# Segment sums as two single-pass products, small products set between those of the convolution, and a round that opens with the convolution

**Profiler page.** One profiled execution on the slowest core, in us unless ns is written; L12 is line 12 of the kernel. 1 busy time (PEld: TensorE's weight loads), 2 busy tenths in 40 slices (PEclk: granted clock), 3 DMA queues, 4 the chain that ended last, 5 costly groups with the idle time before them and its releaser, 6 DMA issues.

```text
span 750.1 us, 11564 instructions
## 1 busy us (share of the span) xinstructions
PE 602.3 (80%) x3082; PEld 412.7 (55%) x3098; DVE 482.6 (64%) x1235; ACT 355.4 (47%) x655; POOL 364.2 (49%) x465
## 2 busy tenths in 40 slices
PE   3039587899789978988997998899669799999920
PEld 1026455576556656566674765577446566666610
DVE  3736847866795786778687667865945344444447
ACT  3534764575456357555634755443411345554500
POOL 4614436532832653283275328326433076667734
PEclk9559799789989989998997899899989899999975
DMA  7200000000000000000000000400010022222246
GB/s 207 51 0 1 29 1 4 26 1 1 22 9 1 0 30 1 1 22 8 1 4 25 2 1 21 177 1 23 29 37 1 15 77 79 69 77 76 61 153 188
DMA packets 33646, 28.78 MB, mean 38 GB/s; under 512 B 7855, under 2 KB 30769, under 8 KB 33344
## 3 DMA queue, kind: packets, MB, share of 16 engines
q1 hardware_dynamic: 28992, 19.14, 9.0%
q0 software_dynamic: 4608, 9.07, 3.7%
HBM read 16.97 MB, written 11.75 MB: 38 GB/s over the span
## 4 chain that ended last, share of the span: by engine, by line
PE 43%; DVE 31%; ACT 11%; issue 8%; POOL 5%; DMA 1%; DVEq 1%; POOLq 0%; ACTq 0%; SPq 0%
PE bank L456 8%; PE bank L739 7%; PE bank L506 4%; PE bank L388 4%; PE bank L756 3%; DVE front L926 3%; DVE x_all L1276 3%; PE bank L523 3%; PE bank L564 2%; PE bank L551 2%; DVE score L1169 2%; DVE mm_ L956 2%; ACT L1476 2%; PE bank L748 2%; ACT xn L1360 2%
## 5 line engine op out<-in xcount | busy, mean ns | idle before, releaser
L1678 POOL TENSOR_TENSOR seg<-adt,cst 128x512 f32<-128x512 f32 x64 | 69.0, 1084 | 82.7 <-PE bank L506 82.6
L506 PE MATMUL bank<-seg,cst 128*128 128x512 f32 x128 | 72.5, 650 | 16.5 <-POOL seg L1678 10.1
L1786 POOL DMA_INDIRECT pairs<-zs,to_row x72 | 71.5, 993 | 28.4 <-issue 26.6
L1469 ACT ACTIVATE bank<-bank 128x512 f32<-128x512 f32 x64 | 37.4, 584 | 88.3 <-PE bank L506 88.0
L456 PE MATMUL bank<-uT_hi,wc 128*128 128x512 f32 x256 | 75.0, 438 | 4.3 <-DVE w_in L948 3.8
L1773 POOL DMA_INDIRECT slots<-xr,slot x64 | 69.2, 1082 | 17.4 <-issue 16.5
L956 DVE TENSOR_TENSOR mm_<-bank,gm 128x512 f32<-128x512 f32 x64 | 44.0, 687 | 46.4 <-ACT bank L1469 46.4
L739 PE MATMUL bank<-work,xnT 128*128 x144 | 73.8, 594 | 0.0
L1234 DVE TENSOR_TENSOR xqr<-magic,bank 128x256 f32<-128x256 f32 x72 | 30.3, 421 | 61.8 <-ACT magic L1574 60.8
L456 PEld LDWEIGHTS bank<-uT_hi,wc 128*128 128x128 f32 x256 | 50.9, 204 | 20.8 <-issue 5.0
L523 PEld LDWEIGHTS bank<-mm_,xdt 128*64 128x64 f32 x512 | 27.7, 141 | 49.9 <-issue 49.9
(11 more groups left out here) (235 smaller groups left out, 1485.2 us busy)
## 6 DMA issues: line engine op xcount, KB each, us to landing
xe<-slots SPq DMA_DIRECT2D x72, 66.0 KB, 1.9
x_all<-in_x SPq DMA_DIRECT2D x8, 256.0 KB, 5.4
work<-in_w SPq DMA_DIRECT2D x1, 2048.0 KB, 7.7
wc<-pairs SPq DMA_DIRECT2D x4, 512.0 KB, 5.6
out<-x_all SPq DMA_DIRECT2D x8, 256.0 KB, 2.6
pairs<-zs,to_row POOLq DMA_INDIRECT x72, 2.4
slots<-xr,slot POOLq DMA_INDIRECT x64, 2.3
work<-in_w SPq DMA_DIRECT2D x1, 1024.0 KB, 9.8
```

Of the source, the lines that this page charges most:

```text
L506: nc.tensor.matmul(seg_ps[:], cst[:, (AFTER, BEFORE)[d], :], seg[:, u % 2, :, :], start=True, stop=True).then_inc(seg_mm, 1)
L1469: act(seg_ps[:], seg_ps[:], ACT.Exp).then_inc(dec_r, 1)
L1678: g.tensor_tensor(seg[:, u % 2, :, :], adt[n % 2][:, c, d * HEADS:(d + 1) * HEADS].unsqueeze(2).to_broadcast([P, HEADS, P]), cst[:, (UPTO, ...
L1786: g.indirect_dma_start(pairs_d, bass.IndirectOffsetOnAxis(ap=to_row[:, n, :], axis=0), ye[:, n, :], None, bounds_check=B * S * TOP - 1, oo ...
```

**Old kernel.**

| | kernel before |
|---|---|
| Median of 3 runs | 752.44 us |
| Profiled execution, its own time | 751.98 us |
| Its span in the trace | 750.1 us |
| PE (TensorE matmul) busy | 602.3 us, 80% |
| DVE (VectorE) busy | 482.6 us, 64% |
| ACT (ScalarE) busy | 355.4 us, 47% |
| POOL (GpSimd) busy | 364.2 us, 49% |
| Chain that ended last | PE 43%, DVE 31%, ACT 11%, issue 8%, POOL 5% |
| L506, segment matmuls, x128 records | 72.5 us, mean 650 ns |
| L1678, seg on POOL, x64 | 69.0 us, mean 1084 ns |
| L1469, exp of the segment sums on ACT, x64 | 37.4 us, mean 584 ns |

**Reference program.**

```python
# x: (8, 512, 128); per batch element, layer 0 then layer 1
xn = layernorm(x)
x = x + log_space_gated_scan(xn, W_f, W_i, W_h) + fp8_gemm(xn, kernel)
xn = layernorm(x)
x = x + mamba2(xn, ...) + top2_of_8_experts(xn, gate_w, w1, w3, w2)

# mamba2, in both directions, 4 heads of 64, state 128, chunks of 128:
zxbcdt = u @ in_proj_w.T                       # z, xBC, dt
xBC = silu(conv4(xBC) + conv_b)                # x (256), B and C of each direction (128 each)
dt = softplus(dt + dt_bias);  a = -exp(A_log) * dt
L = where(i >= j, exp(sum(a[j+1 .. i])), 0)    # the segment sums
Y = (C B^T * L) (x dt) + C states exp(cumsum(a))
y = shift(Y_fw) + shift(Y_bw) + skip terms
out = rmsnorm(y * silu(z)) @ out_proj_w.T
```

**Change tried.** The segment sum of a unit becomes two float32r products that accumulate in one bank: GpSimd writes the mask times the rounded rates (seg_hi), and ScalarE writes the mask times the rest of the rates (seg_lo) in four activations of 128x128, one per head. VectorE makes the rounded rates and the rest once per batch element. The products for the logits, the squares and the cumulative sums are issued one by one between the matmuls of a convolution group. A round begins with the convolution's group 0 in place of layer 0's first gate product, and the transposes of the layer norm come behind it. ScalarE copies the raw products of the last two groups out of PSUM (praw, which shares its buffer with nb), so that VectorE's taps no longer hold the PSUM banks. On VectorE, the rates and the scaled inputs come ahead of mx_finish and mx_neighbours; on ScalarE, groups 6 and 7 come ahead of mx_tapped.

```diff
             def mx_segments(n, u):            # TensorE
                 d = unit(u)[0]
                 pe.wait_ge(seg_r, 8 * n + u + 1)
                 pe.wait_ge(m_r, 8 * n + u)
-                nc.tensor.matmul(seg_ps[:], cst[:, (AFTER, BEFORE)[d], :], seg[:, u % 2, :, :],
-                                 start=True, stop=True).then_inc(seg_mm, 1)
+                nc.tensor.matmul(seg_ps[:], masks[:, d, :], seg_hi[:, u % 2, :, :], start=True, stop=False)
+                pe.wait_ge(rest_r, 8 * n + u + 1)
+                nc.tensor.matmul(seg_ps[:], masks[:, d, :], seg_lo[:, u % 2, :, :],
+                                 start=False, stop=True).then_inc(seg_mm, 1)
...
+            def mx_rests(n, u):               # ScalarE, behind mx_decay(n, u - 1)
+                d, c, _ = unit(u)
+                s.wait_ge(dt_v, 7 * n + 7)
+                s.wait_ge(seg_mm, 8 * n + u - 1)
+                for h in range(HEADS):
+                    one = act(seg_lo[:, u % 2, h, :], cst[:, (UPTO, FROM)[d], :], ACT.Copy,
+                              scale=adt_lo[n % 2][:, c, d * HEADS + h:d * HEADS + h + 1])
+                one.then_inc(rest_r, 1)
...
                     for k, one in enumerate(w):          # TensorE, mx_conv
                         mm = nc.tensor.matmul(ps[:], one, u[:, first + k:first + k + S],
                                               start=(part == 0 and k == 0), stop=(part == 2 and k == len(w) - 1))
-                mm.then_inc(cv_mm, 1)
+                        if part == 2 and k == len(w) - 1:
+                            mm.then_inc(cv_mm, 1)
+                        if between is not None:
+                            between(part * len(w) + k)
...
-                if l0:                                   # TensorE, round_
-                    l0_gates(l, 0)
+                if conv:
+                    mx_conv(c, 0, (lambda q: l0_logits(n, q)) if units else None)
+                if l0:
+                    l0_transpose(l)
                 if gate:
                     mx_shift(n - 1, STEPS - 1)
-                if conv:
-                    mx_conv(c, 0)
                 if units:
                     mx_unit(n, 0)
                     mx_segments(n, 1)
                 if l0:
-                    l0_gates(l, 1)
+                    l0_gates(l, 0)
                 if units:
                     mx_clear(n, 0)
                     mx_clear(n, 1)
                     mx_within(n, 0)
                 if l0:
+                    l0_gates(l, 1)
                     l0_gates(l, 2)
                 if conv:
-                    mx_conv(c, 1)
+                    mx_conv(c, 1, (lambda q: mx_squares(n - 1, q)) if gate else None)
...
-                if gate:
-                    mx_squares(n - 1)
...
-                    mx_conv(c, 4)
-                    mx_conv(c, 5)
-                    mx_sums(c)
+                    mx_conv(c, 4, lambda q: mx_sums(c, q))
+                    mx_conv(c, 5, lambda q: mx_sums(c, 3 + q))
...
-                if l0:
-                    l0_logits(l)
-                if n < B - 2:
-                    l0_transpose(l + 1)
...
-                v.wait_ge(seg_r, 8 * (n - 1))            # VectorE, mx_rates
                 v.tensor_tensor(adt[q][:], dt[q][:], a_neg[:].unsqueeze(1).to_broadcast([P, NT, 8]),
                                 ALU.mult).then_inc(dt_v, 1)
+                v.wait_ge(dt_v, 7 * n + 5)
+                v.wait_ge(seg_r, 8 * (n - 1))
+                v.tensor_copy(adt_hi[q][:], adt[q][:]).then_inc(dt_v, 1)
+                v.wait_ge(dt_v, 7 * n + 6)
+                v.wait_ge(rest_r, 8 * (n - 1))
+                v.tensor_tensor(adt_lo[q][:], adt[q][:], adt_hi[q][:].bitcast(F32), ALU.subtract).then_inc(dt_v, 1)
...
-                if gate:                                 # VectorE, round_
-                    mx_finish(n - 1)
-                if conv:
-                    mx_neighbours(c, 0)
-                    mx_neighbours(c, 1)
+                if conv:
                     mx_rates(c)
                     mx_inputs(c, 0)
                     mx_inputs(c, 1)
+                if gate:
+                    mx_finish(n - 1)
+                if conv:
+                    mx_neighbours(c, 0)
+                    mx_neighbours(c, 1)
...
+                s.wait_ge(nbs_r, 2 * n + 2)              # ScalarE, mx_tap
+                act(praw[:, q, :], ring_ps[q][:], ACT.Copy)
...
-                        v.scalar_tensor_tensor(rows[:, k:S], ring_ps[q][:, 0:S - k], tapc[:, q, TAPS - 1 - k:TAPS - k],
+                        v.scalar_tensor_tensor(rows[:, k:S], praw[:, q, 0:S - k], tapc[:, q, TAPS - 1 - k:TAPS - k],
...
+                    mx_conv(c, 6)                        # ScalarE, round_
+                    mx_conv(c, 7)
                     mx_tapped(c, 0)
                     mx_tapped(c, 1)
-                    mx_conv(c, 6)
-                    mx_conv(c, 7)
```

More of the change, by code:

```diff
@@ L175, in build @@
         gm = sb("gm", [P, 2, NT, P])
-        seg = sb("seg", [P, 2, HEADS, P])
+        seg_hi = sb("seg_hi", [P, 2, HEADS, P], F32R)
+        seg_lo = sb("seg_lo", [P, 2, HEADS, P], F32R)
+        masks = sb("masks", [P, 2, P], F32R)
+        adt_hi = [sb(f"adt_hi{q}", [P, NT, 2 * HEADS], F32R) for q in range(2)]
+        adt_lo = [sb(f"adt_lo{q}", [P, NT, 2 * HEADS]) for q in range(2)]
         mm_ = sb("mm_", [P, 2, HEADS, P])
@@ L181, in build @@
         nb = sb("nb", [P, CT, S])
+        praw = nb
         skip = [w_in[:, 0:CT * S].rearrange("p (c s) -> p c s", c=CT), sb("skip", [P, CT, S])]
@@ L255, in build @@
                              "tap_s", "tap_v"))
+        rest_r = sem("rest_r")
         seg_r, seg_mm, dec_r, m_r, xdd_r, yd_mm, st_mm, stp_r, st_r, yo_mm, yo_r, sh_mm = (
@@ L276, in build @@
                      4: [tm_mm, xdt_r, stp_r, acc_r],
-                     5: [dt_v],
+                     7: [dt_v],
                      6: [st_mm, st_r, yo_mm, yo_r, sh_mm, xdd_r, tap_v],
-                     8: [cv_mm, cv_r, seg_r, seg_mm, dec_r, m_r, yd_mm]}
+                     8: [cv_mm, cv_r, seg_r, rest_r, seg_mm, dec_r, m_r, yd_mm]}
         block = ctx.enter_context(nc.Block())
@@ L382, in l0_gates @@
                     pe.wait_ge(lg_r, l)
-                    pe.wait_ge(dt_v, 5 * l + 1)
+                    pe.wait_ge(dt_v, 7 * l + 1)
                 if g == 1:
@@ L418, in l0_u, with l0_logits, mx_conv @@
                 mm.then_inc(tr2, 1)
[L420 to L426, removed]
+            def l0_logits(l, j):
+                if j == 0:
+                    if l == 0:
+                        pe.wait_ge(ld_b, 16 * len(loads_b))
+                    pe.wait_ge(uT_r, l + 1)
+                    pe.wait_ge(x1_r, l + 1)
+                if j < NT:
                     mm = nc.tensor.matmul(l0b_ps[:, j * SMALL:(j + 1) * SMALL], uT[:, 3 + j * P:3 + (j + 1) * P],
                                           w_in[:, INNER + CONV:], start=True, stop=True)
-                mm.then_inc(lg_mm, 1)
-            def mx_conv(n, j):
+                if j == NT - 1:
+                    mm.then_inc(lg_mm, 1)
+            def mx_conv(n, j, between=None):
                 free = ((gm_r, 2 * n - 1), (gm_r, 2 * n), (sk_r, 2 * n + 1), (sk_r, 2 * n + 2),
-                        (xdt_r, 4 * n + 2), (xdt_r, 4 * n + 4), (tap_v, TAPPED * (n + 1) - 1), (tap_v, TAPPED * (n + 1)))[j]
+                        (xdt_r, 4 * n + 2), (xdt_r, 4 * n + 4), (tap_s, 2 * n + 1), (tap_s, 2 * n + 2))[j]
                 pe.wait_ge(*free)
@@ L468, in mx_timemajor @@
             def mx_timemajor(n, k):
-                pe.wait_ge(cv_r, 8 * n + (3, 4, 7, 8)[k])
+                pe.wait_ge(cv_r, 8 * n + (3, 4, 5, 6)[k])
                 for q in range(4):
@@ L480, in mx_gram @@
             def mx_gram(n, d):
-                pe.wait_ge(cv_r, 8 * n + 6)
+                pe.wait_ge(cv_r, 8 * n + 7 + d)
                 pe.wait_ge(tm_r, 2 * n + 1 + d)
@@ L486, in mx_gram, with mx_sums @@
                 mm.then_inc(g_mm, 1)
[L488 to L496, removed]
+            def mx_sums(n, a):
+                masks = (UPTO, FROM, ONES, ONES, AFTER, BEFORE)
+                if a == 0:
+                    pe.wait_ge(dt_v, 7 * n + 5)
+                    pe.wait_ge(ms_r, n - 1 if n > 1 else 1)
+                    pe.wait_ge(y_r, min(n + 1, B))
+                d = a % 2
+                mm = nc.tensor.matmul(l0a_ps[:, a * 16:(a + 1) * 16], cst[:, masks[a], :],
+                                      adt[n % 2][:, :, d * HEADS:(d + 1) * HEADS], start=True, stop=True)
+                if a == len(masks) - 1:
+                    mm.then_inc(ea_mm, 1)
             def mx_clear(n, ct):
@@ L554, in mx_shift, with mx_squares @@
                 mm.then_inc(sh_mm, 1)
[L556 to L566, removed]
+            def mx_squares(n, q):
+                if q == 0:
+                    pe.wait_ge(sq_r, 2 * n + 2)
+                    if n < B - 1:
```

(74 more changed lines are left out.)

**Forecast.** TensorE was taken as busy nearly throughout, with VectorE setting the pace in one stretch. Per round, 1.8 + 1.4 + 0.5 less 0.4 and 0.2 gave about 3.1 us, 25 us over eight rounds: 727 us, range 708 to 746.

**After the run.** The edit cost 1.3% of the run time.

The changed kernel takes 761.89 us (median of 4 runs, 761.33 to 762.6), beside 752.2 us for the kernel before (4 runs). The ratio is 1.013 with a 95% interval of 1.0099 to 1.0161, so it is slower by about 10 us. The prediction had 727 us.

What follows compares the result with a forecast made beforehand.

Steps and rivals of the forecast that it cites:

- That term: Squares between the products of convolution group 1: at most 0.5 us a round, counted as a gain.
- The segment sums: Segment sums on TensorE: some 0.45 us a unit and 3.6 us a round saved, 1.8 us of it left as gain.
- net cost at 0.2 us a round: ScalarE's added activations and raw copies: about 14 us more work a round, but only 0.2 us net loss.
- The feared case: Rests' 1.65 us in every unit's chain from exp to exp: 64 cost 106 us against about 64 gained; 794 us.
- VectorE's stretch: VectorE, about 326 to 349 us of the round read: runs almost without a gap, sets the pace, isn't shortened.
- what TensorE gains from earlier inputs: Gap of 2.88 us before group 4: earlier scaled inputs remove about 2.3 us, which VectorE gives back.
- The forecast of 0.4 us more: Two small copies added to VectorE's work: 0.4 us a round lost.
- The forecast of 1.4 us a round: Round opening with the convolution: hides about 1.4 us of waits for the norm and its transposes.

**Why the prediction was wrong.**

**The main cause: the squares between the products of convolution group 1.** The change puts eight small products (the squares' sums over channels, which give the mean for the norm) between the matmuls of this group. The prediction allowed it at most 0.5 us a round and entered these 0.5 us as a gain. That term failed, in sign and in size. With the squares alone moved back behind that group, the kernel took 738.4 us instead of 761.9 us, so this one interleaving costs 23.5 us and turns a gain of 14 us into a loss of 10 us. On the work the prediction was right: eight squares take 1.95 us when they stand together, and 0.45 us are needed for each pair of a convolution product and a square, where the product alone takes 0.23 to 0.29 us. What it left at nothing, without a reason, is who waits for the end of the group that they are put into. The loss has two parts:

- About 11 us are a wait. The squares' bank is emptied by ScalarE, behind four new activations of 1.26 us in all. The four write the rests of the rates for the new segment sums. TensorE stood still for 1.33 us inside the group in each full round. With ScalarE's two evictions ahead of those activations, the kernel took 750.9 us.
- About 12.5 us more are the place itself (750.9 to 738.4 us). ScalarE evicts group 1, loads a table (1.28 us) and takes an exp, and VectorE waits for that exp before it goes on to the mean and its long chain. Behind the group, the squares ran during the eviction and the table load; inside it, they put the group's end off. From VectorE's first route reduction in a round (it begins the choice of experts) to the mean of the squares it took 6.81 us with the squares behind the group, 7.92 us with them inside and no wait, and 9.61 us with the wait too. With full float32 segment sums, where nothing waits for the bank in these rounds, moving the squares out took the kernel from 754.5 to 738.9 us, 15.6 us.

Of a whole round, the wait takes 2.2 us (67.96 against 65.76) and the place 1.2 us (65.76 against 64.58). Of the place's loss between the two profiled spans (13.6 us), 5.9 us lie in the five rounds measured, 2.1 us ahead of them and 5.6 us behind them. The time at 1.2 GHz between 60 and 610 us was 99 us with the squares behind the group, 119 us inside without the wait, and 137 us with it. In one of five rounds the group ran almost wholly at the lower clock (0.52 granted for 7 us), and the stretch to the mean took 11.8 us and not 9.05. But the clock isn't needed for what the place costs. Over all runs, the mean granted clock was 0.877 to 0.890 with the squares behind the group and 0.877 to 0.891 inside without the wait. With full float32 segment sums it was 0.903 to 0.911 and 0.898 to 0.913, and the place still cost 15.6 us. With the wait it was 0.869 to 0.872. No run held the clock fixed, so its share alone isn't measured.

**The segment sums.** The prediction counted 3.6 us a round saved on TensorE, half of it (1.8 us, 14 us in all) on the path. The saving itself is there: from a unit's state product to its within products it takes 0.99 us and not 1.39 us at the full clock. But it hardly reaches the end. With the squares behind the group, the kernel took 738.4 us with the two-product sums and 738.9 us with the full float32 ones. With the squares inside and no wait in the rounds measured, the two took 750.9 and 754.5 us, a gain of 3.6 us that is hardly beyond the runs' scatter (ratios to the kernel before of 0.9966 to 1.0018 and of 0.9997 to 1.0049). In the old order of the round the two-product sums even cost 12 us (764.3 against 752.2 us). There the trace has the rests on ScalarE ahead of the norm that TensorE waits for at the round's end, 1.80 us and not 0.63. So the largest term of the forecast gain came to a few us at most. Why the sums do no such harm in the new order wasn't tested alone; the transposes of the norm now have the convolution's group ahead of them, which would fit.

**ScalarE.** The prediction took 1.65 us for the four activations of a unit; they take 1.26 us, and ScalarE got 79 us more work in all, about 10 us a round and not 14. It set their net cost at 0.2 us a round, saying that ScalarE has idle time early in the round. It has, but not in front of the bank that TensorE needs there: taking the segment sums back with the squares inside was worth 7.4 us (754.5 against 761.9 us), though TensorE then had more work. The feared case, the rests in every unit's chain and 794 us, did not come.

**VectorE's stretch.** That it sets the pace was right, and that it takes back what TensorE gains from earlier inputs too. TensorE's wait for the scaled inputs fell from 2.88 to 1.19 us in the round read, and a wait of 2.53 us for the state came behind it. The forecast of 0.4 us more was too small: from the mean to the residual it took 40.0 us and not 38.0. The two copies are 0.4 us of it; the neighbours' sums took 1.2 us more, and the scan or the product behind it 0.7 us more, all beside GpSimd's products, while one product of the scaled inputs took 0.25 us less (0.42 and not 0.67 in the rounds read). With the old order on VectorE the stretch fell to 38.9 us and the kernel to 758.8 us, 3 us of the loss. Whether it would be worth more with the squares out wasn't tried.

**The opening.** The forecast of 1.4 us a round wasn't tested alone. Nor were the other parts that no run took out: the logits and the cumulative sums between the products of groups 0, 4 and 5, and the copies of the raw products. The kernel that has only the squares moved back shows them together: there the stretch from the route reduction to the mean is 1.4 us shorter than before and the one from the residual to the Gram mask 1.3 us shorter, while VectorE's stretch is 2.0 us longer. A steady round is thus hardly shorter than before (64.6 against 65.1 us), where the prediction had 3.1 us less. Its profiled span is 17.2 us shorter (the medians differ by 14), of which 5.8 us lie ahead of the third route reduction, 2.4 us in the next five rounds, and 9.0 us behind them, all of it ahead of the experts' tiles. What gives the time at both ends was not traced to one part of the change.

**What to carry to other kernels.**

Before small products are put between those of a larger group, ask what waits for the end of the larger group, and which bank the small ones need. In this kernel the squares filled time in which another engine evicted a bank and loaded its table; ahead of that eviction, their 1.8 us of work cost 1.1 to 1.5 us a round on the way to the mean, and a wait of 1.33 us on top. Count work saved on an engine only where no other engine's chain sets the pace, and charge the work moved to another engine by what it stands in front of there, not by that engine's idle share.

**What the runs showed of the hardware.**

TensorE did less work in the rounds and yet was hardly less busy (597.9 against 602.3 us), while it ran for 137 us at 1.2 GHz and not for 89 us. An estimate from these numbers fits: 64 units with 0.4 us less each are 26 us, and 48 us more at half the clock add up to 24 us. The two-product segment sums went with more time at 1.2 GHz in all three pairs of kernels that differ in them: 140 against 89 us in the old order, 137 against 85 us with the squares inside the group, 99 against 82 us with them behind it. But that time doesn't rank the kernels: 754.5 us were taken with 85 us of it, and 738.4 us with 99 us.

The group and the squares together take 5.0 us when they stand apart (3.22 us from the group's start to the next product, 1.80 us for the squares) and 5.2 us when they are interleaved without a wait (5.37 us less 0.16 us idle). The products of 512 columns hid nothing of the small ones between them.

With the taps read from SBUF and no longer from PSUM, and VectorE's old order, one of six taps took 1.52 us beside GpSimd's mask product and not 0.74; none of the taps was longer than 0.74 us in the five rounds of the kernel before.
